# A graph network and a mixture of experts on one core: the first group's beginning in another order

## The chip, the core and the metric

The kernel runs on one core of one Trainium2 chip. The metric is the device time of one execution in microseconds (us); the kernel before takes 403.57 us, the median of three runs from 402.66 to 403.92. The core has engines that run side by side, each with its own stream of instructions: TensorE (PE) multiplies matrices, with weight loads (PEld) beside the multiplications; VectorE (DVE) and ScalarE (ACT) work on rows; GpSimd (POOL) does odd jobs and indirect transfers; SyncE (SP) issues transfers (DMAs). The engines wait for each other by semaphores. SBUF is the on-chip memory; PE writes its results into PSUM, eight banks of 128 partitions x 512 fp32 numbers.

## The reference, cut to what matters

```python
x: (64, 128, 128)   # graphs, nodes, features;  adj: (128, 128)
def _slconv(x, adj, S, W):                 # S is adj as well
    support = einsum('bnf,fh->bnh', x, W)
    return einsum('nm,bmh->bnh', adj * S, support)
def gnn(x):
    h = relu(_slconv(x, adj, adj, W1))     # 128 -> 256
    h = relu(_slconv(h, adj, adj, W2))     # 256 -> 512
    return _slconv(h, adj, adj, W3)        # 512 -> 128
x = x + gnn(layernorm(x))
x = x + ffn(layernorm(x), ...)   # top-1 of 8 experts, 128 -> 512 -> 128, with a capacity per expert
```

The change touches only the first steps of gnn on the first two groups of graphs.

## The kernel before, in words

The 64 graphs are worked on in 16 groups of 4 (GB = 4 graphs, W = 512 columns). For a group g the first norm is: sums per row (ln1_sums, DVE), mean and variance (ln1_stats, DVE), the power -1/2 of the variance (power1, POOL), and the row scaling ln1_apply (DVE) into xn, four instructions, one for each graph. Then come six layers on PE:

- A: xn times the transposed adjacency squared (at_f), in fp32, into the bank ps_a (layer_a);
- B: times W1 (gw1), into the two banks ps_b, relu to h1 by ACT, two graphs at a time (layer_b);
- C: times at_f again, into ps_b, one chunk c of 128 features in each bank (layer_c);
- D: times W2 (gw2), four chunks k, into ps_d in turn, relu (layer_d); E: times W3 (gw3), then turned; F: times the adjacency.

Layers A and C multiply in fp32; each such matmul shows as two instructions in the trace. B, D, E and F are done in three matmuls of a faster type each (split): high part times high part, low part times high part, high part times low part. So every operand is cut in two: ACT copies it from PSUM as the rounded high part (high: ax_h, ah_h, and for weights gw1_h, gw2_h, gw3_h), and DVE subtracts that from the full value for the low part (low: ax_l, ah_l, gw1_l ...). A split waits for the high part before its first matmul and for the low part before its third.

Each engine's order is written out by hand. Ahead of the loop stands a beginning: SP loads x, the adjacency and the weights; PE runs matmuls of the identity that compute nothing (keep_clock), turns the squared adjacency, and runs A, B and C of group 0 and A of group 1; then step(0) to step(15), in each of which PE runs D and E of group i between F of group i-1 and A, B and C of group i+1. In step 0 there is no group before, and DVE and ACT do in it what is left of the start (rest_of_start on DVE: W3's low part, the expert biases turned, sums and statistics of group 2). On DVE the beginning is: sums and statistics of group 0, the squared adjacency, gw1_l, row scaling of group 0, at_l, sums of group 1, ax_l, statistics of group 1, gw2_l in two parts, row scaling of group 1, ah_l in two parts, ax_l of group 1. Other lines that matter: SP waits for the row scaling of group 0 before it loads x of group 2 and clears a quarter of the slots in DRAM that tokens are sorted into, and for that of group 1 before x of group 3, the other three quarters (1320 KB each) and the residual rows of group 1. The first scatter into the slots is in step 2. Lines are those of kernel.py: high is L445, low L616, row scaling L650, layer A L983, layer B L994 to L996, layer C L1008, split L955, L956 and L959, keep_clock L965.

Of the kernel before, what the change touches and what calls it, by code (L numbers as in the profile page):

```python
# [25 lines left out]
P = 128  # L26
# [20 lines left out]
def adj_gnn_moe_kernel(nc, x, adj, gnn_w1, gnn_w2, gnn_w3, gate_w, gate_b, w1, b1, w2, b2, out):  # L47
# [35 lines left out]
    with ctx:  # L83
# [114 lines left out]
        a_done, ax_h_set, ax_l_set = sem("a_done"), sem("ax_h_set"), sem("ax_l_set")  # L198
        b_done, h1_set = sem("b_done"), sem("h1_set")
# [17 lines left out]
        y_cut_set, y_inf_set, y_fixed = sem("y_cut_set"), sem("y_inf_set"), sem("y_fixed")  # L217

# [224 lines left out]
        def _(act):  # L443
# [9 lines left out]
            act.wait_ge(gw1_in, 16)  # L453
            high(gw1_h[:, :], gw1[:, :], w_high)
            act.wait_ge(at_done, 1)
            high(at_f[:, :], ps_f[:, 0:P], at_split)
            high(at_h[:, :], ps_f[:, 0:P], at_split)

# [38 lines left out]
            layer_a(0)  # L497
            act.wait_ge(gw2_in, 16)
            for j in range(J1):
                high(gw2_h[:, j, :], gw2[:, j, :], w_high)  # L500
            layer_b(0)
            layer_c(0)
            layer_a(1)
            act.wait_ge(gw3_in, 16)
            high(gw3_h[:, :, :], gw3[:, :, :], w_high)

# [40 lines left out]
            def step(i):  # L547
# [5 lines left out]
                if not first and not last:  # L553
                    layer_a(i + 1)
                layer_d(i, 2)
# [55 lines left out]
        def _(dve):  # L611
# [45 lines left out]
            v.tensor_tensor(adj_sq[:, :], adj_sb[:, :], adj_sb[:, :], ALU.mult).then_inc(sq_done, 1)  # L657
            dve.wait_ge(gw1_in, 16)
            dve.wait_ge(w_high, 1)
            low(gw1_l[:, :], gw1[:, :], gw1_h[:, :], w_low)  # L660
            ln1_apply(0)
            dve.wait_ge(at_split, 2)
            low(at_l[:, :], at_f[:, :], at_h[:, :], at_split)
            ln1_sums(1)
# [119 lines left out]
            layer_a(0)  # L784
            ln1_stats(1)
            dve.wait_ge(gw2_in, 16)
            for j in range(J1):
                dve.wait_ge(w_high, 2 + j)
                low(gw2_l[:, j, :], gw2[:, j, :], gw2_h[:, j, :], w_low)
            ln1_apply(1)  # L790
            layer_c(0)
            layer_a(1)

            def rest_of_start():

                dve.wait_ge(gw3_in, 16)
                dve.wait_ge(w_high, 2 + J1)
                low(gw3_l[:, :, :], gw3[:, :, :], gw3_h[:, :, :], w_low)
                dve.wait_ge(b1_done, 1)
                v.tensor_copy(b1_t[:, :], ps_s[:, 0:E * FC]).then_inc(b1_set, 1)  # L800
                ln1_sums(2)
                ln1_stats(2)

                dve.wait_ge(consts, 9)
                dve.wait_ge(small_in, 48)
# [60 lines left out]
            def step(i):  # L866
# [6 lines left out]
                layer_d(i, 1)  # L873
                if first:
                    rest_of_start()
                if not first and not last:
                    layer_a(i + 1)
# [72 lines left out]
        def _(pe):  # L950
# [24 lines left out]
            def layer_a(g):  # L975
# [4 lines left out]
                for j in range(GB):  # L980
                    if g == 0:
                        pe.wait_ge(xn_set, j + 1)
                    op = mm(ps_a[:, j * P:(j + 1) * P], xn[:, j, :], at_f[:, :], start=True, stop=True)  # L983
                op.then_inc(a_done, 1)

            def layer_b(g, graphs=range(GB)):

                if 0 in graphs:
# [23 lines left out]
            def layer_d(g, k, halves=range(J1)):  # L1012
# [4 lines left out]
                for c in halves:  # L1017
                    if k == 0:
# [28 lines left out]
            def layer_f(g):  # L1047


                if g > 0:  # L1050
                    pe.wait_ge(x1_set, g)
                pe.wait_ge(u_h_set, g + 1)
# [92 lines left out]
            layer_a(0)  # L1145
            keep_clock(ps_e, 4)
            pe.wait_ge(w_high, 1)
            pe.wait_ge(w_low, 1)
            layer_b(0)
            keep_clock(ps_e, 3)  # L1150
            layer_c(0)
            layer_a(1)
            pe.wait_ge(small_in, 48)
            nc.tensor.transpose(ps_s[:, 0:E * FC], b1_in[:, :], ident[0:E * FC, 0:E * FC]).then_inc(b1_done, 1)

            pe.wait_ge(w_low, 1 + J1)
            pe.wait_ge(w_high, 1 + J1)
            pe.wait_ge(at_split, 3)

            def step(i):  # L1160
# [6 lines left out]
                if not first and not last:  # L1167
# [83 lines left out]
```

## Time and profile before

| what | us |
|---|---|
| median of three runs (402.66 to 403.92) | 403.57 |
| the profiled execution, its own time | 404.17 |
| the profiled execution, span of its trace | 402.3 |
| busy in the span: PE, PEld, DVE | 388.1 (96%), 346.7 (86%), 323.5 (80%) |
| busy in the span: ACT, POOL | 232.7 (58%), 180.8 (45%) |

The profile is of one execution; times in its views are in us from the start of the span unless marked ns. An engine is busy while it runs an instruction that computes; waiting, branches and the issue of transfers are not counted. Matmuls are pipelined and their ends are modelled: one can start before the one ahead of it has ended. In a view in order of time, neighbouring instructions of one kind are merged in one row, with their count.

### The profile page before, as it was taken

How to read it: one execution, taken by the hardware profiler on the slowest of the kernel's cores; microseconds unless marked ns; L12 is line 12 of the kernel's file. 1: busy time of each engine (PE TensorE's matmuls, PEld its weight loads, DVE VectorE, ACT ScalarE, POOL GpSimd, SP SyncE). 2: the span in 40 equal slices, each digit the busy share in tenths (PEclk: the TensorE clock that was granted, in tenths of full speed). 3: DMA queues.
4: the chain of work that ended last, by engine and by line, in shares of the span. 5: the costliest groups of instructions: out<-in, count | busy, mean ns of one | idle time of the engine just before them, and what ended most of it. 6: DMA issues, size and time to landing. Idle time of an engine off the chain costs nothing. (4 is left out here: it accounts for less than half of the span.)

```text
span 402.3 us, 7558 instructions
## 1 busy us (share of the span) xinstructions
PE 388.1 (96%) x2596; PEld 346.7 (86%) x2596; DVE 323.5 (80%) x1168; ACT 232.7 (58%) x484; POOL 180.8 (45%) x191
## 2 busy tenths in 40 slices
PE   7999999999999999999999999999999999999990
PEld 6888888888888888888888887999799999989890
DVE  4689889989989989989888867979776777676772
ACT  3544454554554554544444443676888878888760
POOL 2222533433433433433432422257777366655665
PEclk9999999999999999999999999999999999999996
DMA  6980164144144144222112015105322132311001
GB/s 191 355 277 28 55 181 134 59 128 133 57 131 129 58 127 133 64 72 69 56 46 63 21 49 158 41 13 140 101 53 68 31 84 61 97 51 32 6 14 39
DMA packets 50198, 36.24 MB, mean 90 GB/s; under 512 B 4644, under 2 KB 44554, under 8 KB 50160
## 3 DMA queue, kind: packets, MB, share of 16 engines
q1 hardware_dynamic: 39216, 25.98, 22.1%
q0 software_dynamic: 4608, 6.64, 5.1%
q10 hardware_dynamic: 6336, 3.15, 2.7%
q8 instruction: 20, 0.33, 0.4%
q14 instruction: 18, 0.15, 0.1%
HBM read 19.52 MB, written 19.17 MB: 96 GB/s over the span
## 5 line engine op out<-in xcount | busy, mean ns | idle before, releaser
L429 POOL DMA_INDIRECT out<-y,res_row x80 | 81.5, 1019 | 43.8 <-issue 27.2
L388 POOL DMA_INDIRECT slots<-row,slot_no x64 | 63.7, 995 | 74.7 <-DVE slot_no L766 56.4
L1140 PE MATMUL bank<-w_sb,hid 128*128 128x128 f32 x640 | 76.1, 276 | 0.1
L1140 PEld LDWEIGHTS bank<-w_sb,hid 128*128 128x128 f32 x640 | 73.6, 192 | 0.7 <-ACT hid L542 0.5
L478 ACT ACTIVATE h_h<-bank 128x512 fp32r<-128x512 f32 x64 | 38.3, 599 | 57.2 <-PE bank L959 57.2
L542 ACT ACTIVATE hid<-bank,b_t 128x512 f32<-128x512 f32 (+1 forms) x100 | 55.7, 604 | 18.8 <-PE bank L959 18.8
L955 PE MATMUL bank<-ah_h,gw_h 128*128 128x512 f32 x128 | 53.1, 415 | 0.3 <-DVE h_l L673 0.3
L361 POOL TENSOR_TENSOR rstd<-ve,minus_half 128x4 f32<-128x4 f32 x16 | 16.5, 1033 | 78.0 <-DVE ve L642 78.0
L959 PE MATMUL bank<-ah_l,gw_h 128*128 128x512 f32 x128 | 50.5, 394 | 0.0
L956 PE MATMUL bank<-ah_h,gw_l 128*128 128x512 f32 x128 | 50.4, 393 | 0.0
L673 DVE SCALAR_TENSOR_TENSOR h_l<-bank,h_h 128x512 fp32r<-128x512 f32 x64 | 43.7, 684 | 2.7 <-ACT h_h L478 2.2
L955 PE MATMUL bank<-xe_h,w_h 128*128 128x512 f32 (+1 forms) x100 | 37.0, 370 | 0.1
L959 PE MATMUL bank<-xe_l,w_h 128*128 128x512 f32 (+1 forms) x100 | 35.1, 351 | 0.5 <-DVE xe_l L616 0.5
L956 PE MATMUL bank<-xe_h,w_l 128*128 128x512 f32 (+1 forms) x100 | 35.0, 350 | 0.0
L1008 PE MATMUL bank<-at_f,h 128*128 128x128 f32 x256 | 34.8, 280 | 0.0
L844 DVE TENSOR_TENSOR y_bias<-bank,b_sb 128x256 f32<-128x256 f32 x40 | 16.5, 421 | 18.6 <-PE bank L1140 18.5
L1008 PEld LDWEIGHTS bank<-at_f,h 128*128 128x128 f32 x256 | 31.1, 192 | 0.1
L531 ACT ACTIVATE y<-y_bias,taken 128x128 f32<-128x128 f32 x80 | 29.1, 391 | 2.1 <-DVE y_bias L844 2.0
L522 ACT ACTIVATE xe<-taken 128x128 f32<-128x128 f32 x60 | 24.8, 483 | 7.7 <-DVE taken L828 7.7
L955 PEld LDWEIGHTS bank<-ah_h,gw_h 128*128 128x128 f32 x128 | 24.2, 189 | 5.3 <-DVE h_l L673 1.2
L959 PEld LDWEIGHTS bank<-ah_l,gw_h 128*128 128x128 f32 x128 | 24.1, 188 | 5.4
L616 DVE TENSOR_TENSOR ah_l<-bank,ah_h 128x512 fp32r<-128x512 f32 x32 | 22.1, 692 | 7.7 <-ACT ah_h L445 6.6
(122 smaller groups left out, 864.7 us busy)
## 6 DMA issues: line engine op xcount, KB each, us to landing
slots<-no_row SPq DMA_DIRECT2D x4, 1320.0 KB, 8.5
row<-in_x SPq DMA_DIRECT2D x16, 256.0 KB, 3.1
out<-row SPq DMA_DIRECT2D x16, 256.0 KB, 3.4
taken<-slots SPq DMA_DIRECT2D x15, 264.0 KB, 3.0
xin<-in_x ACTq DMA_DIRECT2D x12, 256.0 KB, 2.9
w_in<-in_L_ffn_w SPq DMA_DIRECT2D x8, 256.0 KB, 4.6
w_sb<-in_L_ffn_w SPq DMA_DIRECT2D x8, 256.0 KB, 4.8
taken<-slots SPq DMA_DIRECT2D x10, 132.0 KB, 3.0
```

What stands on the lines that cost most here:

```text
L388: nc.gpsimd.indirect_dma_start(out=slots, out_offset=bass.IndirectOffsetOnAxis(slot_no[g % 2][:, j:j + 1], 0), in_=row[g % 2][:, j, :], in ...
L429: nc.gpsimd.indirect_dma_start(out=out_rows, out_offset=bass.IndirectOffsetOnAxis(res_row[n % YR][:, t:t + 1], 0), in_=y[n % YR][:, t, :], ...
L478: nc.scalar.activation(h2_h[:, k, :], ps_d[k % 2][:, :], ACT.Relu).then_inc(h2_h_set, 1)
L522: op = nc.scalar.activation(xe[:, t, :], r[:, t, 0:D], ACT.Identity, bias=r[:, t, ROW_MEAN:ROW_MEAN + 1], scale=r[:, t, ROW_RSTD:ROW_RSTD ...
L531: op = nc.scalar.activation(y[n % YR][:, t, :], y_bias[n % 2][:, t, :], ACT.Copy, scale=taken[n % RING][:, t, ROW_PROB:ROW_PROB + 1])
L542: nc.scalar.activation(hid[:, k, cols], ps_h[k][:, cols], ACT.Relu, bias=b1_t[:, e * FC + k:e * FC + k + 1]).then_inc(hid_set, 1)
L673: v.scalar_tensor_tensor(h2_l[:, k, :], ps_d[k % 2][:, :], 0.0, h2_h[:, k, :].bitcast(F32), ALU.max, ALU.subtract).then_inc(h2_l_set, 1)
L955: mm(ps, stat_h, mov_h, start=start, stop=False)
L956: mm(ps, stat_l, mov_h, start=False, stop=False)
L959: return mm(ps, stat_h, mov_l, start=False, stop=stop)
L1008: op = mm(ps_b[c][:, j * P:(j + 1) * P], h1[:, j, c * P:(c + 1) * P], at_f[:, :], start=True, stop=True)
L1140: op = mm(dst, hid[:, k, t * P:(t + 1) * P], w2_sb[:, e, k, :], start=k == 0 and t == 2 * half and col == 0, stop=k == FC - 1 and t == 2 * ...
```

## The change

The first group's layer A is cut in two halves of two graphs each. The first half goes into ps_a as before, the second into ps_d[0], a bank that layer D uses only later; ACT and DVE take the high and low parts half by half, and layer B of group 0 waits for each half by itself. On DVE row scaling of group 0 moves ahead of gw1_l, the low part at_l moves into rest_of_start, sums of group 1 move behind ax_l, and row scaling of group 1 moves behind ah_l. On ACT the adjacency's copies move ahead of gw1_h, and the second part of gw2_h moves behind the relu of layer B. Layer A of group 1, with its high and low parts, moves from the beginning into step 0, between D's second and third chunk, where all other groups have it; the turning of the expert biases moves with it, and gw3_h on ACT behind it. PE's waits for gw2's parts go to the first chunk of D that reads them, the wait for at_l to layer F. Two runs of keep_clock matmuls become shorter: 4 to 2 and 3 to 1.

```diff
@@ -196,6 +196,7 @@
 
         ve1_set, rstd1_set, xn_set = sem("ve1_set"), sem("rstd1_set"), sem("xn_set")
         a_done, ax_h_set, ax_l_set = sem("a_done"), sem("ax_h_set"), sem("ax_l_set")
+        a_half_done, ax_half_h_set, ax_half_l_set = sem("a_half_done"), sem("ax_half_h_set"), sem("ax_half_l_set")
         b_done, h1_set = sem("b_done"), sem("h1_set")
         c_done, ah_h_set, ah_l_set = sem("c_done"), sem("ah_h_set"), sem("ah_l_set")
         d_done, h2_h_set, h2_l_set = sem("d_done"), sem("h2_h_set"), sem("h2_l_set")
@@ -216,6 +217,10 @@
 
         y_cut_set, y_inf_set, y_fixed = sem("y_cut_set"), sem("y_inf_set"), sem("y_fixed")
 
+        HALF = W // 2
+        first_a = [(slice(0, HALF), ps_a, a_half_done, ax_half_h_set, ax_half_l_set),
+                   (slice(HALF, W), ps_d[0], a_done, ax_h_set, ax_l_set)]
+
         block = ctx.enter_context(nc.Block())
 
         def pieces_before(n):
@@ -450,11 +455,11 @@
                 src = x_rows[g * W:(g + 1) * W, :].rearrange("(b n) d -> n b d", b=GB)
                 act.dma_start(xin[g % 2][:, :, :], src).then_inc(x_in[g % 2], 16)
 
-            act.wait_ge(gw1_in, 16)
-            high(gw1_h[:, :], gw1[:, :], w_high)
             act.wait_ge(at_done, 1)
             high(at_f[:, :], ps_f[:, 0:P], at_split)
             high(at_h[:, :], ps_f[:, 0:P], at_split)
+            act.wait_ge(gw1_in, 16)
+            high(gw1_h[:, :], gw1[:, :], w_high)
 
             def layer_a(g):
 
@@ -494,16 +499,14 @@
                 act.wait_ge(below_set, g + 1)
                 nc.scalar.activation(expo[:, :, :], below[:, :, :], ACT.Exp).then_inc(expo_set, 1)
 
-            layer_a(0)
+            for cols, bank, done, high_set, _ in first_a:
+                act.wait_ge(done, 1)
+                high(ax_h[:, cols], bank[:, cols], high_set)
             act.wait_ge(gw2_in, 16)
-            for j in range(J1):
-                high(gw2_h[:, j, :], gw2[:, j, :], w_high)
+            high(gw2_h[:, 0, :], gw2[:, 0, :], w_high)
             layer_b(0)
+            high(gw2_h[:, 1, :], gw2[:, 1, :], w_high)
             layer_c(0)
-            layer_a(1)
-            act.wait_ge(gw3_in, 16)
-            high(gw3_h[:, :, :], gw3[:, :, :], w_high)
-
             def w1_high(e):
                 act.wait_ge(w1_come[e % 2], 16 * uses(e))
                 high(w1_h[:, e, :], w1_in[e % 2][:, :], w1_h_set)
@@ -550,8 +553,11 @@
                     load_x(i + 3)
                 layer_d(i, 0)
                 layer_d(i, 1)
-                if not first and not last:
+                if not last:
                     layer_a(i + 1)
+                if first:
+                    act.wait_ge(gw3_in, 16)
+                    high(gw3_h[:, :, :], gw3[:, :, :], w_high)
                 layer_d(i, 2)
                 layer_d(i, 3)
                 if not last:
@@ -655,13 +661,10 @@
 
             dve.wait_ge(adj_in, 16)
             v.tensor_tensor(adj_sq[:, :], adj_sb[:, :], adj_sb[:, :], ALU.mult).then_inc(sq_done, 1)
+            ln1_apply(0)
             dve.wait_ge(gw1_in, 16)
             dve.wait_ge(w_high, 1)
             low(gw1_l[:, :], gw1[:, :], gw1_h[:, :], w_low)
-            ln1_apply(0)
-            dve.wait_ge(at_split, 2)
-            low(at_l[:, :], at_f[:, :], at_h[:, :], at_split)
-            ln1_sums(1)
 
             def layer_a(g):
                 dve.wait_ge(ax_h_set, g + 1)
@@ -781,15 +784,18 @@
                 with nc.allow_low_precision("slot numbers are integers under 2 ** 24"):
                     v.tensor_reduce(slot_no[g % 2][:, :], slot_hot[:, :, :], AX_X, ALU.add).then_inc(slot_set, 1)
 
-            layer_a(0)
+            for cols, bank, _, high_set, low_set in first_a:
+                dve.wait_ge(high_set, 1)
+                low(ax_l[:, cols], bank[:, cols], ax_h[:, cols], low_set)
+            ln1_sums(1)
+            dve.wait_ge(xn_set, GB)
             ln1_stats(1)
             dve.wait_ge(gw2_in, 16)
             for j in range(J1):
                 dve.wait_ge(w_high, 2 + j)
                 low(gw2_l[:, j, :], gw2[:, j, :], gw2_h[:, j, :], w_low)
+            layer_c(0)
             ln1_apply(1)
-            layer_c(0)
-            layer_a(1)
 
             def rest_of_start():
 
@@ -799,8 +805,11 @@
                 dve.wait_ge(b1_done, 1)
                 v.tensor_copy(b1_t[:, :], ps_s[:, 0:E * FC]).then_inc(b1_set, 1)
                 ln1_sums(2)
+                dve.wait_ge(xn_set, 2 * GB)
                 ln1_stats(2)
 
+                dve.wait_ge(at_split, 2)
+                low(at_l[:, :], at_f[:, :], at_h[:, :], at_split)
                 dve.wait_ge(consts, 9)
                 dve.wait_ge(small_in, 48)
 
@@ -871,10 +880,10 @@
                 if not first:
                     residual_stats(i - 1)
                 layer_d(i, 1)
+                if not last:
+                    layer_a(i + 1)
                 if first:
                     rest_of_start()
-                if not first and not last:
-                    layer_a(i + 1)
                 if not first:
                     ln2_apply(i - 1)
                 layer_d(i, 2)
@@ -978,14 +987,25 @@
                 if g > 0:
                     pe.wait_ge(xn_set, GB * g + GB)
                 for j in range(GB):
-                    if g == 0:
-                        pe.wait_ge(xn_set, j + 1)
                     op = mm(ps_a[:, j * P:(j + 1) * P], xn[:, j, :], at_f[:, :], start=True, stop=True)
                 op.then_inc(a_done, 1)
 
+            def layer_a_first():
+
+                for half, (_, bank, done, _, _) in enumerate(first_a):
+                    for j in range(2 * half, 2 * half + 2):
+                        pe.wait_ge(xn_set, j + 1)
+                        op = mm(bank[:, j * P:(j + 1) * P], xn[:, j, :], at_f[:, :], start=True, stop=True)
+                    op.then_inc(done, 1)
+
             def layer_b(g, graphs=range(GB)):
 
-                if 0 in graphs:
+                if g == 0:
+
+                    _, _, _, high_set, low_set = first_a[graphs[0] // 2]
+                    pe.wait_ge(high_set, 1)
+                    pe.wait_ge(low_set, 1)
+                elif 0 in graphs:
                     pe.wait_ge(ax_h_set, g + 1)
                     pe.wait_ge(ax_l_set, g + 1)
                 for j in graphs:
@@ -1015,6 +1035,10 @@
                 if k >= 2:
                     pe.wait_ge(h2_l_set, J2 * g + k - 1)
                 for c in halves:
+                    if g == 0 and k == 0:
+
+                        pe.wait_ge(w_high, 2 + c)
+                        pe.wait_ge(w_low, 2 + c)
                     if k == 0:
                         pe.wait_ge(ah_h_set, J1 * g + c + 1)
                     cols = slice(k * P, (k + 1) * P)
@@ -1049,6 +1073,8 @@
 
                 if g > 0:
                     pe.wait_ge(x1_set, g)
+                else:
+                    pe.wait_ge(at_split, 3)
                 pe.wait_ge(u_h_set, g + 1)
                 split(ps_f[:, :], at_h[:, :], at_l[:, :], u_h[:, :], u_l[:, :], True, True,
                       lambda: pe.wait_ge(u_l_set, g + 1)).then_inc(f_done, 1)
@@ -1142,20 +1168,14 @@
                                 stop=k == FC - 1 and t == 2 * half + 1 and (n > 1 or half == 1))
                 op.then_inc(y_done, 1)
 
-            layer_a(0)
-            keep_clock(ps_e, 4)
+            layer_a_first()
+            keep_clock(ps_e, 2)
             pe.wait_ge(w_high, 1)
             pe.wait_ge(w_low, 1)
-            layer_b(0)
-            keep_clock(ps_e, 3)
+            layer_b(0, range(GB // 2))
+            layer_b(0, range(GB // 2, GB))
+            keep_clock(ps_e, 1)
             layer_c(0)
-            layer_a(1)
-            pe.wait_ge(small_in, 48)
-            nc.tensor.transpose(ps_s[:, 0:E * FC], b1_in[:, :], ident[0:E * FC, 0:E * FC]).then_inc(b1_done, 1)
-
-            pe.wait_ge(w_low, 1 + J1)
-            pe.wait_ge(w_high, 1 + J1)
-            pe.wait_ge(at_split, 3)
 
             def step(i):
                 first, last = i == 0, i == NG - 1
@@ -1164,7 +1184,10 @@
                     layer_f(i - 1)
                 layer_d(i, 0, range(1, J1))
                 layer_d(i, 1)
-                if not first and not last:
+                if first:
+                    pe.wait_ge(small_in, 48)
+                    nc.tensor.transpose(ps_s[:, 0:E * FC], b1_in[:, :], ident[0:E * FC, 0:E * FC]).then_inc(b1_done, 1)
+                if not last:
                     layer_a(i + 1)
                 layer_d(i, 2)
                 layer_d(i, 3)
```

## Rows read from the trace of the kernel before

**Rows 1.** Stretches: start:end, length, busy time and instructions of each engine, granted clock, DMA.
```profile
0.00:15.47 15.47, 12.65 (x85) 11.99 (x85) 8.55 (x34) 6.13 (x12) 4.71 (x17) 1.00 0.75 236
15.47:24.00 8.53, 8.49 (x43) 6.86 (x43) 6.50 (x21) 4.64 (x8) 1.01 (x1) 1.00 1.05 392
...
90.00:112.00 22.00, 22.00 (x140) 19.36 (x139) 20.50 (x79) 11.56 (x21) 9.01 (x10) 1.00 0.39 114
```

**Rows 2.** PE in order of time: start, duration, line, tiles, count, [idle before].
```profile
5.51 1.54 PE L965 MATMUL bank<-ident 128*128 128x128 f32 x8
7.62 1.17 PE L983 MATMUL bank<-at_f,xn 128*128 128x128 f32 x8 [0.56 <-DVE xn L650]
...
10.36 0.36 PE L994 MATMUL bank<-gw_h,ax_h 128*128 128x256 f32 x1 [0.68 <-DVE ax_l L616]
...
12.52 1.95 PE L1008 MATMUL bank<-at_f,h 128*128 128x128 f32 x16
14.30 1.06 PE L983 MATMUL bank<-at_f,xn 128*128 128x128 f32 x8
...
15.47 0.50 PE L955 MATMUL bank<-ah_h,gw_h 128*128 128x512 f32 x1
...
16.96 0.39 PE L955 MATMUL bank<-ah_h,gw_h 128*128 128x512 f32 x1
...
17.64 0.39 PE L955 MATMUL bank<-ah_h,gw_h 128*128 128x512 f32 x1
...
18.54 0.51 PE L955 MATMUL bank<-ah_h,gw_h 128*128 128x512 f32 x1
```

**Rows 3.** DVE in order of time.
```profile
6.79 0.43 DVE L616 TENSOR_TENSOR gw_l<-gw,gw_h 128x256 fp32r<-128x256 f32 x1 [1.60 <-ACT gw_h L445]
7.13 1.11 DVE L650 TENSOR_SCALAR xn<-xin,mv,rstd 128x128 f32<-128x128 f32 x4
...
8.36 0.86 DVE L632 BATCH_NORM_STATS2 stat<-xin 128x6 f32<-128x128 f32 x4
9.52 0.69 DVE L616 TENSOR_TENSOR ax_l<-bank,ax_h 128x512 fp32r<-128x512 f32 x1 [0.30 <-ACT ax_h L445]
...
12.28 1.11 DVE L650 TENSOR_SCALAR xn<-xin,mv,rstd 128x128 f32<-128x128 f32 x4 [0.38 <-POOL rstd L361]
14.24 0.69 DVE L616 TENSOR_TENSOR ah_l<-bank,ah_h 128x512 fp32r<-128x512 f32 x1 [0.85 <-ACT ah_h L445]
...
19.78 0.68 DVE L616 TENSOR_TENSOR gw_l<-gw,gw_h 128x512 fp32r<-128x512 f32 x1
...
27.28 0.69 DVE L616 TENSOR_TENSOR ah_l<-bank,ah_h 128x512 fp32r<-128x512 f32 x1 [1.60 <-ACT ah_h L445]
```

**Rows 4.** POOL in order of time.
```profile
5.15 1.04 POOL L361 TENSOR_TENSOR rstd<-ve,minus_half 128x4 f32<-128x4 f32 x1 [3.58 <-DVE ve L642]
6.16 0.53 POOL L364 MEMSET no_row<- 128x528 f32 x1
...
10.78 1.39 POOL L361 TENSOR_TENSOR rstd<-ve,minus_half 128x4 f32<-128x4 f32 x1 [3.93 <-DVE ve L642]
12.13 0.20 POOL L368 MEMSET ones<- 128x128 bf16 x1
```

**Rows 5.** ACT in order of time.
```profile
6.59 0.26 ACT L445 ACTIVATE at_f<-bank 128x128 f32<-128x128 f32 x1
...
8.82 0.60 ACT L445 ACTIVATE ax_h<-bank 128x512 fp32r<-128x512 f32 x1 [1.81 <-PE bank L983]
9.31 1.14 ACT L445 ACTIVATE gw_h<-gw 128x512 fp32r<-128x512 f32 x2
11.34 0.60 ACT L468 ACTIVATE h<-bank 128x512 f32<-128x512 f32 x1 [0.89 <-PE bank L996]
```

**Rows 6.** Row scaling: count, ns least/median/largest, first and last start.
```profile
L650 DVE TENSOR_SCALAR xn<-xin,mv,rstd x16: 340/342/351, 7.1 to 36.0; 128x128 f32<-128x128 f32 x16
```

**Rows 7.** The load of group 3's x: count, KB, us from issue to landing.
```profile
xin<-in_x SPq DMA_DIRECT2D x1, 256.0 KB, 3.0
```

## The prediction

> **What bounds the kernel now.** The table of stretches comes first [rows 1]. From 15.47 us on TensorE (PE) is busy 8.49 of 8.53 us, and later stretches have it busy all the time (22.00 of 22.00 in the one shown). So from the first instruction of step 0's layer D the kernel is bound by PE, and whatever PE is given earlier there arrives at the end. Ahead of it, in the first 15.47 us, PE is busy 12.65 us, but a good part of that is keep_clock, matmuls of the identity that compute nothing. That stretch is a chain of handovers between engines, and it is read in the order-of-time views of PE, VectorE (DVE), GpSimd (POOL) and ScalarE (ACT) [rows 2 to 5]: pow on POOL, row scaling (xn) and layer A, the split into ax_h and ax_l, layer B, the relu copies h, layer C, the split into ah_h and ah_l, layer D. The reader is to see how long each link waits for the one before. The sum below is made on this one execution: span 402.3 us, its own time 404.17 us, so 1.87 us lie around the span; it stood 0.6 us over the median, 403.57 us.
>
> **The change, link by link.** All times below are from the span's start. fp32 matmuls are two instructions each, called passes here.
>
> Row scaling. POOL's first pow ends at 5.15 + 1.04 = 6.19 [rows 4]; but DVE runs the first weights' low part at 6.79 and xn only from 7.13 [rows 3], because xn is queued behind it. In group 1 xn began 0.11 after pow (10.78 + 1.39 = 12.17, then 12.28) [rows 3, 4]. Moved ahead, xn starts at 6.30. Its four instructions take 1.11 together and 0.34 each [rows 3, 6], so they end at 6.64, 6.90, 7.15 and 7.41: 0.83 earlier. at_f moves ahead on ACT too; it was ready at 6.85 even in the old order [rows 5] and costs nothing either way.
>
> Layer A. PE took the first xn 0.15 after its end (7.13 + 0.34 = 7.47, then 7.62) [rows 2, 3]. The new 6.64 + 0.15 = 6.79 falls into the eight keep_clock passes that end at 7.05 [rows 2]; passes start 0.11 apart and last 0.28, so the next can start at about 6.90. Passes follow at 0.11; the first half ends at about 7.51, the second, held by the last xn, at 7.41 + 0.15 + 0.11 + 0.28 = 7.95, where the whole ended at 8.79 before.
>
> The split of AX in halves. ACT began 0.03 after PE's end and took 0.60 for 512 columns and 0.26 for 128 [rows 2, 5], so 0.37 for 256 by a straight line: halves at 7.55 to 7.92 and 7.99 to 8.36. DVE has the weights' low part (0.43) behind it by 7.76, then the two lows, taken at the 0.43 of that 128x256 row [rows 3]: 7.95 to 8.38 and 8.41 to 8.84. Layer B's first half starts 0.15 later (as 9.52 + 0.69 = 10.21, then 10.36 [rows 2, 3]), at 8.53: 1.83 earlier. Its second half finds its data at 8.99, before PE asks for it at 9.24. Two copies cost 0.74 where one cost 0.60, but only the first half's 0.37 is on the path.
>
> At this place the Trainium skill speaks against the change. The row: POOL's memset of no_row runs from 6.16 for 0.53 [rows 4], so the moved xn now falls beside it. In group 1 the memset of ones (12.13, 0.20) also lay over the start of xn, which came 0.11 behind pow at its normal pace [rows 3, 4]. The Trainium skill, "SBUF — State Buffer", section "Who interferes with whom", says that a VectorE tensor_scalar in a two-port mode and a GpSimd operation shut each other out for a whole instruction, the later one waiting; by that xn would start near 6.80 and the sum below would lose about 0.4 us. The row disagrees with it, for a smaller memset. I take no delay and keep 0 to 0.5 as its bounds, 0.5 being the rest of that memset [rows 4].
>
> Layers B and C. ACT's h began 0.98 after layer B did (10.36, 11.34) [rows 2, 5]: 9.51. The second half of B is six more passes at about 0.115 (half the columns of layer D's 0.228, an estimate): h at 10.21 to 10.81. gw2's first part sits on ACT between ax_h and h. Before, ACT took it without a wait at 9.31 [rows 5]; even if the weights arrive no sooner, it delays h's second half by 0.14 at most, and that is its bound (0 to 0.14, taken 0). The second part (0.62) now follows h at 10.73, in ACT's wait for layer C. Layer C's first chunk needs both h: its last four passes start at 10.93 and end at 10.93 + 3 x 0.11 + 0.28 = 11.54; eight more at 0.11 (16 took 12.52 to 14.30 [rows 2]) end at 12.43.
>
> The split of AH, and layer D. ah_h: 11.58 to 12.18 and 12.47 to 13.07 (0.60 each). ah_l at 0.69 each, 0.03 behind [rows 3]: 12.21 to 12.90 and 13.10 to 13.79. Layer D's first chunk starts at about 12.3 and now meets its inputs as they come: its last pass, which reads the second ah_l, starts near 13.87, so D's second chunk (k=1) starts at 14.10, against 16.96 [rows 2]. That is 2.86 earlier, two small stalls of about 0.2 each included. On DVE, xn of group 1 was ahead of ah_l at 12.28 and is now behind it, at 13.75 to 14.86; group 1's sums and statistics and gw2's two low parts took it from 8.36 to 12.28 before, waits included, with ax_l (0.69) among them: 3.2 without that. They now have from 8.84 to 12.21, 3.4, so 0.15 is to spare before ah_l asks [rows 3]. POOL's pow of group 1 ends before 11.9, 1.8 ahead of its reader.
>
> What comes back into step 0. Layer A of group 1 and the transpose of b1 ran at 14.30 to 15.47 [rows 2] and now stand between k=1 and k=2. k=1 is six passes of 0.228 (16.96 to 17.64 is three [rows 2]): 14.10 to 15.47. Nine and a half passes' worth at 0.11 is 1.03, and 1.17 by the old stretch. k=2 so starts at 16.50 to 16.64, against 18.54. The stall in front of the old k=2 (18.33 to 18.54, for h2_l) disappears under layer A. The net gain is **1.9 to 2.04 us, taken as 2.0**.
>
> What hides the rest. xn of group 1 ends at 14.86 and PE asks for it at 15.6. DVE's rest_of_start now stands after layer A's low and carries at_l too. It began at 19.78 and DVE had done step 0's own work at 27.28 - 1.60 = 25.68, 5.9 later [rows 3]. In the new order ax_l of group 1 ends near 18.0 (layer A's end at 16.66, ACT 0.6, DVE 0.7); 5.9 and at_l's 0.3 (an estimate from the 0.43 of twice the columns) give 24.2. So DVE gains 1.5 where PE gains 2.0; of the 1.60 us that it was idle ahead of its next low, of group 1's layer C, some 1.1 remain, and beyond that PE would stall one for one. The load of group 3's x on SP waits for xn of group 1 and so goes out 1.5 us later (13.4 to 14.9), with the slot clears and the next rows behind it. It landed 3.0 us after its issue [rows 7], so at about 18, and DVE reads it some 1.4 before the 24.2 (sums of 0.86 and statistics), at 22.8. The clears' first reader is a scatter in step 2.
>
> So the profiled execution would be 404.17 - 2.0 = 402.2 us, and the median 403.57 - 2.0 = **401.6 us**.
>
> **The rivals.** (a) The small gain. DVE, not PE, sets step 0: it gains 1.5 where PE gains 2.0, and if the sums and lows run into each other (the 0.15 in front of ah_l gone, 0.5 lost to the memset, 0.14 to gw2) the gain ends at 2.0 - 0.15 - 0.5 - 0.14 = 1.2, and 0.8 with another 0.4 of handovers: 402.4 to 402.8 us. For it: DVE's slack there is tenths of a microsecond. Against it: single waits in the old trace repeat to a few hundredths.
>
> (b) Slower: the clock. The eight passes that begin at 5.51 take 1.54 where eight of the same size at 14.30 take 1.06 [rows 2]: PE's clock rose from 1.2 to 2.4 GHz among them, shortly before 7 us; the change halves the first keep_clock and cuts the second from three to one. If the clock fell back between layers A and C and stayed low, the 12 passes of B at 0.115, 16 of C at 0.11 and the first 12 of D at 0.228 (5.9 us in all [rows 2]) would take twice that: 5.9 lost against 2.0 gained, or 407.5 us. It decides once more than 2 us of passes run at 1.2 GHz. Against it: the old trace had PE idle between 7.05 and 7.62 and for 0.7 us before 10.36 [rows 2] with no fall afterwards, and the new order has shorter gaps, 0.3 at most.
> The Trainium skill, "TensorE: Matmul & The Clock Gate", section "HAM oscillation — how this bites in real kernels", tells of kernels whose PE falls back to 1.2 GHz in its waits; this trace shows waits without it.
>
> (c) Given back later: the clears, 1.5 us later, hold up x of group 3. It would have to land 5 us later than reckoned before DVE notices, since it goes out ahead of them on the same queue. Then up to all 2.0 is lost: 403.6.
>
> **How the numbers follow.** What a measurement of this kernel can tell from no change is about 0.3%, or 1.2 us. The forecast, gain 1.4 to 2.4, has 0.79; (a) 0.14; (b) 0.04; (c) 0.03. Most of (a) and all of (c) is no change. Faster 0.80 (a hundredth of it from (a)), same 0.16, slower 0.04. The range: 400.9 is a gain of 2.7, the sum with both small stalls of layer D gone and 0.3 for the spread of a median; 402.9 is a gain of 0.7, the end of (a). It leaves out (b), (c) and little else.
>
> **What would show it.** xn of group 0 at 6.3; layer B at 8.5; D's first pass at 12.3 and k=1 at 14.1; layer A of group 1 directly behind k=1 at 15.6 with no wait on xn; k=2 at 16.5 to 16.6; DVE idle before the next layer C's low; a span of 400.3. Passes of layer C that start 0.22 apart would be (b); a DVE wait for xin in step 0, (c); xn at 6.8 with the memset ahead of it, the price of the shared port. The prediction is wrong if k=2 starts after 17.3, or if it starts on time and the span is not shorter by as much.

## The result, and the profile after

The changed kernel takes 402.03 us (median of seven, 401.97 to 402.33) against 403.21 us (seven, 402.66 to 403.92): a ratio of 0.9972, 95% interval 0.9963 to 0.9981, so 0.8 to 1.5 us faster, 1.2 by the medians. The forecast was a gain of 2.0 us and 401.6. Sign and range held; the size did not, and the experiments had to find where the rest went. The first pair of traces would not have asked the question: the span went from 402.3 to 400.2, 2.1 us, as forecast, and by luck, as shown below.

PE in order of time, changed kernel (start, duration, line, tiles, count), to be laid beside [rows 2]:
```profile
7.00 1.13 PE L998 MATMUL bank<-at_f,xn 128*128 128x128 f32 x8 [0.45 <-DVE xn L656]
...
8.70 0.36 PE L1014 MATMUL bank<-gw_h,ax_h 128*128 128x256 f32 x1
...
10.38 2.23 PE L1028 MATMUL bank<-at_f,h 128*128 128x128 f32 x16
12.50 0.47 PE L964 MATMUL bank<-ah_h,gw_h 128*128 128x512 f32 x1
...
14.37 0.40 PE L964 MATMUL bank<-ah_h,gw_h 128*128 128x512 f32 x1
...
15.85 0.24 PE L1189 MATMUL bank<-ident,b_in 32*128 32x32 f32 x1
16.02 1.16 PE L990 MATMUL bank<-at_f,xn 128*128 128x128 f32 x8
16.93 0.48 PE L964 MATMUL bank<-ah_h,gw_h 128*128 128x512 f32 x1
```
Layer D (the first row of L964) starts 3 us earlier than the 15.47 of before, but layer A of group 1 now stands inside step 0, and the third chunk (the last row) is 16.93 against 18.54: 1.6 us. This start of the third chunk is the yardstick for all that follows, since both orders have done the same PE work by then, but for four keep_clock matmuls.

DVE in order of time, changed kernel, beside [rows 3]:
```profile
6.30 1.12 DVE L656 TENSOR_SCALAR xn<-xin,mv,rstd 128x128 f32<-128x128 f32 x4 [1.04 <-POOL rstd L366]
7.34 0.41 DVE L622 TENSOR_TENSOR gw_l<-gw,gw_h 128x256 fp32r<-128x256 f32 x1
8.13 0.87 DVE L622 TENSOR_TENSOR ax_l<-bank,ax_h 128x256 fp32r<-128x256 f32 x2 [0.37 <-ACT ax_h L450]
...
12.38 0.69 DVE L622 TENSOR_TENSOR ah_l<-bank,ah_h 128x512 fp32r<-128x512 f32 x1 [0.19 <-ACT ah_h L450]
13.28 0.69 DVE L622 TENSOR_TENSOR ah_l<-bank,ah_h 128x512 fp32r<-128x512 f32 x1 [0.20 <-ACT ah_h L450]
13.89 1.11 DVE L656 TENSOR_SCALAR xn<-xin,mv,rstd 128x128 f32<-128x128 f32 x4
...
25.67 0.69 DVE L622 TENSOR_TENSOR ah_l<-bank,ah_h 128x512 fp32r<-128x512 f32 x1 [1.22 <-ACT ah_h L450]
```
Row scaling begins at 6.30 as reckoned, and what followed it in the forecast is there in the same order, up to 0.3 later. The last row's 1.22 us of idle time says that DVE's fuller step 0 is still hidden (1.1 was reckoned).

### The profile page after: what moved, and what is told of

It reads as the page before. It is cut to its first block and busy times, and to the rows that moved or that the text cites. A ratio compares the mean times of both kernels' runs of the same rounds, so it can differ in the third digit from the quotient of the medians.

```text
span 400.2 us, 7547 instructions
## 1 busy us (share of the span) xinstructions
PE 387.1 (97%) x2588; PEld 345.1 (86%) x2588; DVE 323.9 (81%) x1169; ACT 232.7 (58%) x485; POOL 180.0 (45%) x191
## 5 line engine op out<-in xcount | busy, mean ns | idle before, releaser
L964 PE MATMUL bank<-ah_h,gw_h 128*128 128x512 f32 x128 | 53.0, 414 | 0.6 <-DVE h_l L676 0.6
L964 PE MATMUL bank<-xe_h,w_h 128*128 128x512 f32 (+1 forms) x100 | 37.0, 370 | 0.1
L964 PEld LDWEIGHTS bank<-ah_h,gw_h 128*128 128x128 f32 x128 | 24.2, 189 | 5.1 <-DVE h_l L676 1.0
L965 PEld LDWEIGHTS bank<-ah_h,gw_l 128*128 128x128 f32 x128 | 24.2, 189 | 4.1
```

Source lines behind the costliest of these rows:

```text
L964: mm(ps, stat_h, mov_h, start=start, stop=False)
L965: mm(ps, stat_l, mov_h, start=False, stop=False)
```

## The experiments

Two theories stood at the start. The chain theory: the whole gain is made in the first 17 us, along the handovers that the prediction follows. The rival: more is gained there and later work takes a part back. All twelve runs stand in this table behind the first pair; the five columns in the middle are starts in us from the profiled execution (gw1_h on ACT, the first xn on DVE, the layers on PE, and layer D's third chunk in step 0), and the ratio is to runs of the kernel before on the same chip at the same time, whose medians were 403.22, 403.05 and 403.10. The start of xn itself differs by some tenths between traces, so distances counted from xn are also given below.

| kernel | gw1_h | xn | layer B | layer D | third chunk | median us | ratio, 95% |
|---|---|---|---|---|---|---|---|
| before, first trace | 6.26 | 7.13 | 10.36 | 15.47 | 18.54 | 403.21 | |
| before_again | 5.39 | 6.25 | 9.58 | 14.69 | 17.76 | 403.07 | 1.0001 (0.9992 to 1.0010) |
| changed | 6.02 | 6.30 | 8.70 | 12.50 | 16.93 | 402.03 | 0.9972 (0.9963 to 0.9981) |
| scaling_alone | 6.11 | 6.24 | 9.64 | 14.75 | 17.82 | 403.12 | 0.9993 (0.9982 to 1.0003) |
| one_bank | 6.05 | 6.20 | 9.55 | 13.38 | 17.82 | 402.96 | 0.9994 (0.9985 to 1.0003) |
| a1_early | 5.77 | 6.05 | 8.45 | 14.33 | 17.39 | 402.87 | 0.9996 (0.9988 to 1.0005) |
| w1_late_old | 5.71 | 6.58 | 9.90 | 15.01 | 18.08 | 403.40 | 1.0004 (0.9996 to 1.0013) |
| w1_late_new | 6.08 | 6.22 | 8.71 | 12.50 | 16.92 | 401.86 | 0.9972 (0.9961 to 0.9982) |
| w1_later_old | 7.13 | 8.00 | 11.95 | 17.08 | 20.15 | 404.62 | 1.0035 (1.0021 to 1.0049) |
| w1_later_new | 6.90 | 6.27 | 8.67 | 12.50 | 16.94 | 402.03 | 0.9968 (0.9955 to 0.9982) |
| memset_early | 5.94 | 6.16 | 8.36 | 12.19 | 16.62 | 401.67 | 0.9962 (0.9948 to 0.9976) |
| d_order | 6.06 | 6.20 | 8.60 | 12.40 | 16.61 | 401.60 | 0.9964 (0.9951 to 0.9977) |
| better | 6.16 | 6.25 | 8.45 | 12.28 | 16.50 | 401.74 | 0.9964 (0.9952 to 0.9975) |
| clock_kept | 6.29 | 6.43 | 8.99 | 12.95 | 17.38 | 402.41 | 0.9980 (0.9970 to 0.9990) |

### The kernel before, a second time

No edit.

> The kernel before, once more, for a second trace of it. Chain theory: the change's gain is made in the first 17 us and is 1.6 us (third chunk of layer D in step 0 at 18.54 before, 16.93 after); the other 0.5 us by which the two spans differ came at 240 to 290 us, in the first tail steps, by the chance of that one execution. Then a second trace has the third chunk at 18.5 +- 0.1 and the turn of step 1 within 0.1 of 41.5, and a span near 401.4 rather than 402.3. Rival, a loss downstream: the change gains 2.0 or more at first and later work takes part of it back; then the turns of later steps in this trace are not at the same distance from the changed kernel's, 1.56, all through.

The third chunk was at 17.76, not at 18.5 as the chain theory expected. The 1.6 us of the first pair of traces was half an accident of one execution. ACT in order of time, second trace of the kernel before, then DVE in the same trace:
```profile
5.39 0.42 ACT L445 ACTIVATE gw_h<-gw 128x256 fp32r<-128x256 f32 x1 [3.31 <-DMA gw<-in_L_gnn_W]
```
```profile
5.91 0.42 DVE L616 TENSOR_TENSOR gw_l<-gw,gw_h 128x256 fp32r<-128x256 f32 x1 [0.77 <-ACT gw_h L445]
6.25 1.11 DVE L650 TENSOR_SCALAR xn<-xin,mv,rstd 128x128 f32<-128x128 f32 x4
```
and the load of W1 (KB, us from issue to landing), first trace of before, then second:
```profile
gw<-in_L_gnn_W SPq DMA_DIRECT2D x1, 128.0 KB, 4.4
```
```profile
gw<-in_L_gnn_W SPq DMA_DIRECT2D x1, 128.0 KB, 3.5
```
W1 landed 0.9 earlier, so its low part (L616) began at 5.91 instead of 6.79, and the row scaling queued behind it (L650) began 0.34 later, as in [rows 3]: at 6.25 instead of 7.13. POOL's power ended at 6.14 in this trace (5.10 and 1.04), and in the changed kernel row scaling begins 0.03 after that power (6.27, then 6.30), so here the queue cost under 0.1 us. The old order did not cost 0.83 us each time; it cost 0.1 to 0.8 us in these two traces, by when W1 came. The rival, a loss downstream, falls with the rows of group 0's and group 14's turned layer E (L1044, L1068 in the changed kernel), second trace of before, then changed kernel:
```profile
25.67 0.60 PE L1044 MATMUL bank<-ident,u_t 128*128 128x128 f32 x4
...
236.55 0.60 PE L1044 MATMUL bank<-ident,u_t 128*128 128x128 f32 x4
```
```profile
24.84 0.60 PE L1068 MATMUL bank<-ident,u_t 128*128 128x128 f32 x4
...
235.95 0.60 PE L1068 MATMUL bank<-ident,u_t 128*128 128x128 f32 x4
```
The distance is 0.83 at the first and 0.60 at the second, and the last matmuls are 0.8 apart again (391.0 and 390.2): what is gained ahead of step 1 arrives, with a few tenths of drift either way. In all fourteen traces the last matmul begins 373.0 to 374.1 us after the third chunk, and in the five with PE's old order (both of before, scaling_alone, w1_late_old, w1_later_old) 373.2 to 373.7: nothing behind the third chunk is seen to hang on the order. The gain is 0.8 by this trace and 1.6 by the first; the medians say 0.8 to 1.5. The first is the odd one: in the ten traces in which W1 is issued at 1.84 it landed 3.0 to 3.8 us later nine times and 4.4 once, in that trace. So 0.8 is the gain over an execution with W1 on time, at the lower end of the interval, and a late W1 adds to it. That execution took 402.80 us, 0.3 under the median of its kernel. How often W1 is late in the timed executions was not measured, and whether that makes up the step from 0.8 to the 1.2 of the medians stays open.

### The late landing, made on purpose

Issue order of two loads exchanged, in the kernel before and in the changed one:
```diff
-            sp.dma_start(gw1[:, :], gnn_w1).then_inc(gw1_in, 16)
             load_x(1)
+            sp.dma_start(gw1[:, :], gnn_w1).then_inc(gw1_in, 16)
```

> The kernel before with W1's load issued behind that of group 1's x instead of ahead of it, so that W1 lands later than 6.2 us. In the first trace of before W1 landed 4.4 us after its issue and the high part gw1_h ran at 6.26; in the second 3.5 us and 5.39, and row scaling began 0.88 earlier. Landing theory: in the old order row scaling waits behind W1, so this kernel is like the first trace in every execution: row scaling at 7.1 to 7.8, layer D's third chunk at 18.5 to 19.2, ratio to before 1.001 to 1.003. Rival, the 0.8 between the two traces has another source: third chunk at 17.8, ratio 1.000.

> The changed kernel with the same late load of W1. Landing theory: row scaling no longer waits for W1, which is next needed by layer B; xn at 6.3, layer A at 7.0, third chunk at 16.9 to 17.2, ratio to before as of the changed kernel, 0.997, to 0.998. Rival, the late landing is only moved on to layer B: third chunk at 17.7 or later, ratio 0.999.

The exchange moved W1 less than meant, and the times expected for the old order were missed: gw1_h ran at 5.71, between the two traces. Row scaling followed at 6.58, 0.87 behind, and the third chunk came at 18.08, also between them. The ratio's interval holds 1.0000, so by itself this pair only supports the relation. So W1 was put behind W3 as well:
```diff
-            sp.dma_start(gw1[:, :], gnn_w1).then_inc(gw1_in, 16)
             load_x(1)
-            sp.dma_start(gw2[:, :, :], ...)
             sp.dma_start(gw3[:, :, :], ...)
+            sp.dma_start(gw1[:, :], gnn_w1).then_inc(gw1_in, 16)
+            sp.dma_start(gw2[:, :, :], ...)
```

> The kernel before with the loads in the order x, adjacency, group 1's x, W3, W1, W2, so that W1 lands near 7 us. In three traces of the old order row scaling began 0.86 to 0.87 after the start of gw1_h (6.26, 5.39, 5.71), which starts as W1 lands, and layer D's third chunk followed it at 11.4 to 11.5. Landing theory: gw1_h at 6.7 to 7.2, row scaling 0.87 later, third chunk 11.4 to 11.5 after that, at 19.0 to 19.6; median 1.2 to 1.8 us over before. Rival, the relation is chance or only a part of it: third chunk under 18.5, median within 0.5 of before.

> The changed kernel with the same loads. Landing theory: row scaling at 6.2 to 6.3 as ever, W1's parts done by 7.9, in time for layer B; third chunk at 16.9 to 17.1, and the distance to the old order with the same loads is 2.0 us or more. Rival, W1's late parts hold up the copies of layer A in ACT's and DVE's order: third chunk at 17.4 or later.

Now it is plain. The old order loses 1.5 us (404.62 against 403.10) and the new one nothing (third chunk 16.94; 402.03), with the same loads in both. With four landings in the old order, row scaling starts 0.86 to 0.87 after gw1_h each time. The third chunk follows row scaling by 11.41, 11.51 and 11.50 in three of them. In the fourth it was 12.15 behind, and the 0.65 us more go with PE's clock. Stretches of that kernel (start:end, length, busy time and instructions of PE, PEld, DVE, ACT, POOL, granted clock):
```profile
5.30:8.60 3.30, 1.39 (x11) 1.18 (x11) 0.95 (x4) 0.75 (x3) 1.60 (x3) 1.00 0.99 299
8.70:12.00 3.30, 3.30 (x17) 3.17 (x16) 2.28 (x12) 1.59 (x3) 0.00 (x0) 0.50 0.59 192
12.10:15.00 2.90, 2.90 (x26) 2.90 (x27) 2.49 (x7) 1.20 (x2) 2.23 (x7) 1.00 0.88 339
```
and PE in order of time:
```profile
8.48 1.89 PE L983 MATMUL bank<-at_f,xn 128*128 128x128 f32 x8 [1.91 <-DVE xn L650]
10.16 1.92 PE L965 MATMUL bank<-ident 128*128 128x128 f32 x8
11.95 0.42 PE L994 MATMUL bank<-gw_h,ax_h 128*128 128x256 f32 x1
```
PE waited 1.91 us for xn; after that its clock was granted at 0.50, 1.2 GHz, and layer A's eight passes took 1.89 instead of the 1.17 in [rows 2]. So the fall that the prediction's rival (b) feared does exist, in this one trace, and it was the old order that had it. The execution took 405.69 us, among the longest of its kernel (403.61 to 406.07), so its trace shows more than the 1.5 us of the medians.

### The parts of the change, one at a time

Row scaling ahead, alone, on the kernel before:
```diff
-            low(gw1_l[:, :], gw1[:, :], gw1_h[:, :], w_low)   # with its two waits
             ln1_apply(0)
+            low(gw1_l[:, :], gw1[:, :], gw1_h[:, :], w_low)
```
(and on ACT at_f and at_h ahead of gw1_h).

> Of the change only the order on DVE and ACT: row scaling ahead of the first weights' low part, the adjacency's copies ahead of their high part. Chain theory: xn at 6.3, layer A at 7.0 instead of 7.62, layer B at 9.7 instead of 10.36, layer D's third chunk at 17.9 instead of 18.54; 0.6 us faster than before, ratio 0.9985. Rival, another link bounds layer D (the statistics and power of group 1): nothing, ratio 1.000.

Nothing against the second trace of before (17.82 and 17.76), and 0.72 against the first. Its median is 403.12 against 403.22, its interval holds 1. In these 11 runs it spread from 402.91 to 403.39, the kernel before from 402.76 to 405.13 in 27: that fits an order whose worth is to be safe from a late W1, but the two counts differ and the spread is not tested. By the ratio the order alone is worth 0.3 us (-0.1 to 0.7); from its third chunk to the changed kernel's it is another 0.89 (17.82, 16.93), and together that is the 1.2 of the medians, an estimate.

The changed kernel with layer A of group 0 whole, in one bank:
```diff
-        first_a = [(slice(0, HALF), ps_a, ...), (slice(HALF, W), ps_d[0], ...)]
+        first_a = [(slice(0, W), ps_a, a_done, ax_h_set, ax_l_set)]   # and the loops over it
```

> The changed kernel with the first group's layer A whole, in one bank, copied whole. Chain theory: the halves are worth about 0.9 us: layer B at 9.6 instead of 8.70, layer D's third chunk at 17.8 instead of 16.93; ratio to before 0.9993 to 0.9980 by what else the chip does. Rival, the halves give nothing because the second half's copies end as late as one whole copy would and layer C waits for both: layer B at 9.6 but the third chunk at 17.0 to 17.2.

The halves are worth 0.89 us (17.82 against 16.93; 0.9 by the ratios, 0.9994 against 0.9972), and without them the rest of the change gains nothing over the second trace of before: layer D starts 1.3 earlier (13.38 against 14.69), and layer A of group 1, put back in behind it, eats that.

The changed kernel with layer A of group 1 back in the beginning:
```diff
+            ln1_apply(1)          # on DVE
             layer_c(0)
-            ln1_apply(1)
+            layer_a(1)            # PE, ACT, DVE; with b1's turning and gw3_h
...
-                if not last:
+                if not first and not last:
                     layer_a(i + 1)
```

> The changed kernel with group 1's layer A, its row scaling and its copies back in the beginning, between layer C and step 0. Chain theory: layer D starts near 14.4 instead of 12.5, without its stalls of 0.5, but with the old wait of 0.2 in front of the third chunk, which starts at 17.4 instead of 16.9; so moving layer A into step 0 is worth 0.5. Rival, with the halves in place it is worth nothing, as it was worth nothing without them (third chunk at 17.82 both in the trace with one bank and in that with the old order): 16.9 to 17.0.

17.39, where the chain theory had 17.4, but in this trace xn began 0.25 earlier than in the changed kernel's (6.05 against 6.30). Counted from xn the third chunk comes 11.34 behind instead of 10.63, so moving layer A into step 0, with the row scaling that goes with it, is worth 0.7 and not the expected 0.5. The rows agree that row scaling of group 1 ahead of ah_l holds layer D up: the first ah_l runs at 12.92 there, 12.38 in the changed kernel. The parts do not add. From xn to the third chunk it is 11.57 us with neither (scaling_alone), 11.62 with the move alone (one_bank), 11.34 with the halves alone (a1_early) and 10.63 with both; the ratios, 0.9993, 0.9994, 0.9996 and 0.9972, say the same. (scaling_alone also keeps keep_clock's counts and the places of at_l and of the sums of group 1.)

The changed kernel with keep_clock at its old counts:
```diff
-            keep_clock(ps_e, 2)
+            keep_clock(ps_e, 4)
...
-            keep_clock(ps_e, 1)
+            keep_clock(ps_e, 3)
```

> The changed kernel with keep_clock at four and three matmuls again, as before the change. Chain theory: PE has the shorter waits of the new order and the old number of passes fills more than them: layer B about 0.1 later than 8.7, layer C's first half 0.4 later than 10.38, its second half held to about 11.3, third chunk 0.2 to 0.4 later than 16.94. Rival, the matmuls keep PE's clock up where it would fall: the same or earlier, with a narrower spread of times than 401.97 to 402.33.

0.45 later at the third chunk, and 402.41 against 402.03, with ratios whose intervals overlap. Of the 0.45, 0.13 come from a later start of xn and another 0.16 from layer A, which began 0.85 after xn instead of 0.69, ahead of both counts that were changed. That leaves 0.16 for the counts in this trace. In the old order PE still sat idle for 0.68 us behind the first of these runs [rows 2]; ahead of layer C it was not idle, so whether the second run was free there was not tested.

### The memset beside row scaling

POOL's memsets of no_row ahead of power1(0):
```diff
+            nc.gpsimd.memset(no_row[:, :, :], 0.0)...   # and the second one
             power1(0)
-            nc.gpsimd.memset(no_row[:, :, :], 0.0)...
```

> The changed kernel with POOL's two memsets of no_row ahead of the first power instead of behind it. In the changed kernel's trace the first of the four row scalings took 0.547 us where the others took 0.33 to 0.35, and ended 0.08 after the memset. Shared-port theory: the memset held it up by 0.2 us; without it the first takes 0.34, layer A starts at 6.8 instead of 7.00, layer B at 8.5, layer D's third chunk at 16.7. Rival, the first instruction behind a wait is simply longer: 0.55 again and layer A at 7.0.

Row scaling of group 0 (count, ns least/median/largest, first and last start), changed kernel, then with the memsets ahead:
```profile
L656 DVE TENSOR_SCALAR xn<-xin,mv,rstd x4: 327/344/547, 6.3 to 7.1; 128x128 f32<-128x128 f32 x4
```
```profile
L656 DVE TENSOR_SCALAR xn<-xin,mv,rstd x4: 341/342/345, 6.2 to 6.9; 128x128 f32<-128x128 f32 x4
```
The largest, 547 ns, is the first of the four; with the memset gone it is 345 at most, layer A starts 0.49 after xn instead of 0.69, and the third chunk 10.47 after xn instead of 10.63. The rival, a longer first instruction, falls. In the second trace of before, where W1 was early and row scaling so came beside the memset too, the first was also longer, 474 ns, though it followed gw1_l without idle time:
```profile
L650 DVE TENSOR_SCALAR xn<-xin,mv,rstd x4: 340/340/474, 6.3 to 7.0; 128x128 f32<-128x128 f32 x4
```
Only the first is late: the four together take 1.12 us with and without the memset, and the 0.2 is handed on because PE starts on the first.

### Two edits of the start, and both together

Layer D of step 0 in the order of its inputs:
```diff
+                if first:
+                    layer_d(i, 1, range(1))
                 layer_d(i, 0, range(1, J1))
-                layer_d(i, 1)
+                layer_d(i, 1, range(1, J1) if first else range(J1))
```

> The changed kernel with step 0's first two chunks of layer D taken in another order: the halves that read the first ah of both chunks, then those that read the second. Chain theory: the two stalls in front of the second ah's matmuls (13.36 to 13.47 and 13.94 to 14.03 in the changed kernel, and what comes of the first) fall away under three matmuls that are ready; third chunk at 16.6 instead of 16.93, 0.3 us faster than the changed kernel. Rival, the relu copies of the first chunk, now later, hold up the third: no gain.

> The changed kernel with POOL's memsets of no_row ahead of the first power and with step 0's first two chunks of layer D in the other order, together. Alone they brought the third chunk from 16.94 to 16.63 and to 16.62. Chain theory: they lie in the same chain at different places, so the third chunk is at 16.3 and the median near 401.3, ratio 0.9955. Rival, they remove the same wait: 16.6, ratio 0.9963.

Alone, the new order of layer D brings the third chunk to 16.61, as expected (16.6), 0.1 of it from an earlier xn. Together with the memsets it is at 16.50 and not at 16.3, but xn began 0.1 later than in the run with the memsets alone; counted from xn the four are 10.63, 10.47, 10.41 and 10.24, and the two do add (0.16, 0.22, 0.39). In the medians it cannot be seen: 401.67, 401.60 and 401.74, all intervals overlapping with each other and with the changed kernel's; the ratio of the last, 0.9964, is nearer to the rival's 0.9963, and its interval holds 0.9955 as well. The profiled execution of the last had the third chunk 0.43 ahead of the changed kernel's and still the longer span, 400.6 against 400.2, because of one wait in the last group's step, for xe, the tokens that come back out of the slots. PE's waits from 234 to 300 us (total, count, longest), first trace of before, changed kernel, then both edits:
```profile
PE bank L1105 <- DVE xe L814: 0.6, 1, 0.6
PE bank L959 <- DVE xe_l L616: 0.5, 1, 0.5
PE bank L955 <- DVE h_l L673: 0.3, 1, 0.3
```
```profile
PE bank L964 <- DVE h_l L676: 0.6, 1, 0.6
PE bank L968 <- DVE xe_l L622: 0.3, 1, 0.3
```
```profile
PE bank L1131 <- DVE xe L823: 0.8, 1, 0.8
PE bank L964 <- DVE h_l L676: 0.6, 1, 0.6
PE bank L968 <- DVE xe_l L622: 0.4, 1, 0.4
```
The wait for xe, 0.4 to 1.0 us, is in nine of the fourteen traces, and in each of the nine DVE in turn had waited for the load out of the slots (taken, 0.3 to 0.9 us). It is in all five with PE's old order and in four of the other nine, so the change alone does not decide it. It also tells why the first pair of spans differed by 2.1 and not by 1.6: the distance between the two kernels' matmuls is 1.6 until 242 us, falls to 1.2 there as the changed kernel waits longer for h_l, and grows to 1.8 at xe and 2.1 at xe_l. With the second trace of before the same waits cancel: 0.8 ahead of them, 0.8 behind.

## Why the prediction was right or wrong, point by point

**What bounds the kernel: right.** What the start gains is still there at 239 us within 0.3 us, in every pair of traces compared. In the last group's step waits for h_l, xe and xe_l add or take up to 0.8, as the last kernel shows.

**Row scaling: right for the new order, wrong for the old.** xn at 6.30, as written, though by two differences that cancel: POOL's power ended at 6.27 and not at 6.19, and xn began 0.03 behind it and not 0.11. The step that failed is the sentence that xn had begun at 7.13 because it is queued behind W1's low part, used as if W1 always landed at 6.2. The queue is the cause; the price is a landing time, 3.5 us after issue in one execution and 4.4 in another, and 0.78 us of the forecast 2.0 (18.54 less 17.76 at the third chunk) was that one landing. The claim in rival (a) that single waits repeat to a few hundredths was the same mistake: this handover between engines did (0.86 to 0.87, four times), the wait for a DMA did not. Against the second trace the same working would have given 17.76 - 16.57 = 1.2; the steps below took 0.4 of that, which leaves the 0.83 that the two traces show. The median was closer than the gain, 402.03 against 401.6, by luck: the forecast started from 403.57, the median of three runs, and seven have 403.21, so 0.36 of the missing gain does not show in it. That the spans differ by the 2.1 of the forecast is luck too: 0.78 is W1's late landing, and 0.5 came in the last group's step.

**The memset: a term mis-sized at 0.** It cost 0.2 us at the first xn and 0.16 at the third chunk. The group-1 rows taken as proof overlap xn's first 0.05 us only, with a memset that was nearly over. The row shows the end of the first xn 0.2 late and 0.08 behind the memset's, with its start on time. The Trainium skill, "SBUF — State Buffer", section "Who interferes with whom", says that a VectorE instruction in a two-port mode and a GpSimd one shut each other out, the first to issue holding the ports for its whole instruction. These rows agree with its sign; by that rule xn would have started and ended 0.5 later.

**Layers A to D: right in order, 0.17 to 0.27 late.** B at 8.70 (8.53 forecast), ah_l at 12.38 and 13.28 (12.21 and 13.10), D at 12.50 (12.3), k=1 at 14.37 (14.10): most of it the memset's 0.2 handed on, for with the memset away D starts 6.03 after xn, where the forecast had 6.0 and the changed kernel 6.20.

**Step 0: the upper of the two prices.** From k=1's end, 14.37 + 1.37 = 15.74, to the third chunk, 16.93, took 1.19; 1.17 by the old rows was right and 1.03 by counting passes was too little. No wait on xn, no DVE wait for x of group 3, and 1.22 of DVE's idle time left, all as written.

**The rivals.** (a) came closest in size, 1.2 to 0.8, but mostly by another mechanism than its own: DVE did not set step 0, and of its terms the memset alone came true, with 0.16 of the 0.5. (b) did not occur. Its counter-argument held for the waits of the new order, 0.45 at most where it had 0.3, but in w1_later_old PE's clock did fall after a longer one. (c) did not occur. **The chances:** 0.80 on faster by over 0.3% was too much; the result, 0.28%, lies at that bound. The gain of 1.4 to 2.4 had 0.79, and 1.2 is below it.

## What to carry to other kernels

A start that waits for loads has to be read from two traces before a saving of a fraction of a per cent is priced: a wait whose releaser is a DMA gets a range, not the one duration. Row scaling ahead of the weights is worth nothing in an execution with an early load and 0.8 us in one with a late load; the gain that repeats came from handing a tile over in halves, and only together with clearing the next consumer's queue. When waits shrink, the filler matmuls and idle-time chores that cost nothing in them must shrink or move too.

## What the runs showed of the hardware that was not expected

A POOL memset of 0.53 us lengthened a DVE tensor_scalar begun 0.06 us after it from 0.34 to 0.55 us. The landing of one 128 KB load, issued third at 1.84 us, ranged from 3.0 to 4.4 us after issue over the traces in which it was issued there. And PE's granted clock fell to 0.50 after it had stood idle for 1.91 us between short bursts, while the idle 0.56 and 0.68 us of the first trace of before [rows 2] left it at 1.00.
